# A decoder layer on one core: two loops written out, and four per-step copies replaced by reads in place

## The chip, the cores and the metric

The kernel runs on one core of a Trainium2 chip. The metric is device time in microseconds (us) of one execution, the median of several runs. Engines are named as in the profile: PE (TensorE matmuls), PEld (TensorE weight loads, which run ahead of the matmuls), DVE (VectorE), ACT (ScalarE), POOL (GpSimd), SP (SyncE, which issues the transfers).

## The reference

Two sequences of 1024 tokens with 256 channels go through a Mamba-2 mixer and a gated MLP, a cross attention over 77 context rows, and a second gated MLP with integer weights. After each of the three parts a layer norm follows. The two parts that the change touches are the state-space scan and the attention:

```
zxbcdt = einsum('bld,ed->ble', rmsnorm(u), in_proj_w);  z, xBC, dt = split(zxbcdt)
xBC = silu(causal_conv(xBC) + conv_b);  x, Bm, Cm = split(xBC)
dt = softplus(dt + dt_bias);  dA = exp(-exp(A_log) * dt)
def step(h, (dA_t, dt_t, B_t, x_t, C_t)):        # 8 heads of 64, state of 128
    h = h * dA_t + einsum('bh,bn,bhp->bhpn', dt_t, B_t, x_t)
    return h, einsum('bhpn,bn->bhp', h, C_t)
y = scan(step) + D * x;  mixer = rmsnorm(y * silu(z), ssm_norm_w) @ out_proj_w.T
...
q, k, v = x @ Wq.T + bq, ctx @ Wk.T + bk, ctx @ Wv.T + bv     # 16 heads of 16
cross = softmax(q @ k.T / 4) @ v @ Wo.T
```

## The kernel before, in words

There is no scheduler: each engine has its own hand-written program, and semaphores alone order them (`wait_ge` waits for a count, `then_inc` raises one). Tokens stand in 16 tiles of 128. Weights of the wide products are split into a high and a low part, so one product is three matmuls.

The order of the work is: input projection and convolution (to about 107 us in the profile), the scan (about 107 to 222 us), the first gated MLP (to about 336 us), queries and attention (to about 456 us), the second gated MLP (to the end).

**The scan** takes 16 steps, n = 0 to 15, alternating between the two sequences b = 0 and 1: step n works on chunk c of sequence b, with n = 2c + b and tile = 8b + c. In each step

- POOL spreads the 16 log decays of a tile over a 128x2048 triangle with one affine_select (`spread_decay`, L567). It first copies the 16 columns from `log_parts`, which lies in the tile `hs`, to a fixed place `a_step` in the tile `work` (L565). It also weighs the state input (`weigh_state`, L576) and multiplies the skip input (`skip_input`, L581).
- PE runs, in this order: `fill_intra` (L1585, 8 heads), `fill_decay` of the next step (four 512-column products, at the helper's line L1435), `fill_inter` of the next step (L1435), `fill_gain` (L1596), the transposes of the gated output (L1550), and `project_gated` of the step before (12 products of 256 columns, L1435).
- ACT copies the gated output's transpose (L801), the new state (L818), and the B and C tiles of the next step: `copy_cb` (L823) moves 128x256 from `cb`, in the tile `wide`, to `cb_step`, in the tile `work`. `fill_inter` and `fill_gain` read `cb_step` and wait for the semaphore `cb_copied`. Then come squares (L807), the drain of the projection (L813) and the exponential of the decays (`exp_decay`, L828).
- DVE sums, weighs and gates (L1156, L1172, L1164), decays y and the state (L1192, L1186) and masks the decays (`mask_decay`, L1179).

**The attention** takes 16 steps too. In step n PE transposes the probabilities of step n-2 (`transpose_prob`, L1738), forms the scores of step n (`scores`, L1765: 8 products of 154 columns on quarters of the array), transposes the output of step n-3 (L1776), weighs the values of step n-2 (L1753) and projects step n-3 (L1435). POOL copies the 128x256 queries of a step from `qT` to `q_step` (L675), both in `att_work`, two steps ahead; `scores` reads `q_step` and waits for `q_copied`. DVE takes maxima and differences (L1377, L1381), ACT the exponentials (L989) and the drains (L973, L965). Steps 0 and 1 of PE also form the queries of the third and fourth block of tokens: `queries` (L1435), with parts cut by ACT and DVE (L946, L1336).

**The loops.** On every compute engine both run through the helper `steps`: the first passes and the last are written out, the rest is a hardware loop over a register, whose body holds two steps. The scan has passes c = 1 to 6 in the loop (steps 2 to 13), the attention c = 2 to 7 (steps 4 to 15). In the loop a count that a wait needs is a register, worked out by an instruction of its own (REGISTER_ALU in the program, FUSED_REGOPS and ALU_OP in a trace). `wait_alone` is a guarded wait for such a count.

```python
def steps(engine, first, count, peeled=1, last=0):
    yield from range(first, first + peeled)
    with engine.Fori(first + peeled, count - last) as i:
        yield i
    yield from range(count - last, count)
```

Of the kernel before, what the change touches and what calls it, by code (L numbers as in the profile page):

```python
# [109 lines left out]
def steps(engine, first, count, peeled=1, last=0):  # L110


    yield from range(first, first + peeled)
    with engine.Fori(first + peeled, count - last) as i:
        yield i
    yield from range(count - last, count)


# [4 lines left out]


def wait_alone(engine, semaphore, count):


    if not isinstance(count, int):
        engine.compute_val(count)
        engine.wait_ge(semaphore, 1)  # L130
    engine.wait_ge(semaphore, count)


def decoder_program(nc, d):
# [8 lines left out]
    with ctx:  # L143
# [103 lines left out]
        cb_step = carve(work, at, BATCH, 2, P)  # L247
# [3 lines left out]
        a_step = carve(work, at, 2, SSM_HEADS)  # L251
# [32 lines left out]
        q_step = carve(att_work, at, BATCH, KD, P)  # L284
# [60 lines left out]
        a_copied, a_upper_ready = sem("a_copied"), sem("a_upper_ready")  # L345
        decay_filled, decay_ready, edges_ready = sem("decay_filled"), sem("decay_ready"), sem("edges_ready")
        edges_filled = sem("edges_filled")
        cb_copied, mask_ready = sem("cb_copied"), sem("mask_ready")
# [35 lines left out]
        q_filled, q_ready, q_copied = sem("q_filled"), sem("q_ready"), sem("q_copied")  # L384
# [45 lines left out]
        def holds(n, least, below=TILES):  # L430

            return not isinstance(n, int) or least <= n < below
# [13 lines left out]
        def _(sp):  # L446
# [36 lines left out]
            sp.wait_ge(cb_copied, TILES)  # L483
# [17 lines left out]
        def _(pool):  # L501
# [58 lines left out]
            def spread_decay(n, tile):  # L560
# [35 lines left out]
            for c in steps(pool, 0, CHUNKS, last=1):  # L596
# [98 lines left out]
        def _(act_e):  # L695
# [141 lines left out]
            copy_cb(0, step_of(0, 0)[1], 0)  # L837
            exp_decay(0)
            for c in steps(act_e, 0, CHUNKS, last=1):
                for b in range(BATCH):  # L840
# [6 lines left out]
                    if holds(n, 0, TILES - 1):  # L847
                        copy_cb(n + 1, step_after(c, b)[1], 1 - b)
# [127 lines left out]
            for c in steps(act_e, 0, CHUNKS, 2):  # L976
                for b in range(BATCH):
                    n, tile = step_of(c, b)
                    peeled = isinstance(n, int)
                    if not peeled or n >= 2:  # L980
                        drain_probT(n - 2, 0), drain_probT(n - 2, 1)
                    if not peeled or n >= 3:
                        drain_attT(n - 3)
                    if not peeled or n >= 2:
                        drain_probT(n - 2, 2)
# [5 lines left out]
                    if peeled and n == 0:  # L991
# [17 lines left out]
        def _(dve):  # L1009
# [157 lines left out]
            def weigh_input(n, tile):  # L1167

                need(dve, intra_filled, n)
                if holds(n, 1):  # L1170
                    need(dve, xw_ready, min(n, STATE_STEPS) if isinstance(n, int) else n)
# [31 lines left out]
            for c in steps(dve, 0, CHUNKS, last=1):  # L1203
# [162 lines left out]
            for c in steps(dve, 0, CHUNKS, 2):  # L1366
                for b in range(BATCH):
# [16 lines left out]
                    if peeled and n == 0:  # L1384
                        query_hT_low(3)
# [522 lines left out]
```

## Time and profile before

| | |
|---|---|
| runs (3) | 572.29, 576.12 and 578.91 us, median 576.12 us |
| profiled execution, its own time | 571.57 us |
| its span, first to last instruction | 569.4 us |
| mean granted TensorE clock | 0.961 |
| busy: PE, PEld, DVE, ACT, POOL | 512.7, 433.8, 361.4, 267.8, 208.9 us |

The span is one execution taken by the hardware profiler; the 2.17 us between it and the execution's own time lie around it. A matmul's listed length covers its way through the array, so neighbours overlap; what a series of matmuls costs is read from start to start. Busy shares are averages over stages with different limits, so the change is read in the two stages that it touches.

### The profile page before, as it was taken

How to read it: one execution, taken by the hardware profiler on the slowest of the kernel's cores; microseconds unless marked ns; L12 is line 12 of the kernel's file. 1: busy time of each engine (PE TensorE's matmuls, PEld its weight loads, DVE VectorE, ACT ScalarE, POOL GpSimd, SP SyncE). 2: the span in 40 equal slices, each digit the busy share in tenths (PEclk: the TensorE clock that was granted, in tenths of full speed). 3: DMA queues.
4: the chain of work that ended last, by engine and by line, in shares of the span. 5: the costliest groups of instructions: out<-in, count | busy, mean ns of one | idle time of the engine just before them, and what ended most of it. 6: DMA issues, size and time to landing. Idle time of an engine off the chain costs nothing.

```text
span 569.4 us, 9212 instructions
## 1 busy us (share of the span) xinstructions
PE 512.7 (90%) x3190; PEld 433.8 (76%) x3190; DVE 361.4 (63%) x655; ACT 267.8 (47%) x529; POOL 208.9 (37%) x195
## 2 busy tenths in 40 slices
PE   4879998799999984997999979799999989999994
PEld 3758886578788773876777868689899778888974
DVE  3798989658877876634745334677787555465333
ACT  4766767635545537431435042766656343323130
POOL 2250000566777634481646370120000024334161
PEclk9979999789999997896999999999999999999998
DMA  8600000000000006000000000000000000010111
GB/s 293 183 8 1 1 1 0 2 1 2 0 0 0 0 19 240 0 1 1 1 0 1 0 1 1 1 2 0 0 0 0 0 1 2 0 38 2 37 38 37
DMA packets 11880, 13.01 MB, mean 23 GB/s; under 512 B 5450, under 2 KB 10058, under 8 KB 11594
## 3 DMA queue, kind: packets, MB, share of 16 engines
q1 hardware_dynamic: 11850, 12.62, 6.9%
q8 instruction: 18, 0.29, 0.2%
q14 instruction: 12, 0.10, 0.1%
HBM read 10.35 MB, written 2.26 MB: 22 GB/s over the span
## 4 chain that ended last, share of the span: by engine, by line
PE 78%; DVE 8%; ACT 6%; issue 4%; POOL 2%; DMA 1%; SPq 0%; POOLq 0%; ACTq 0%; DVEq 0%
PE psum L1435 43%; PE psum L1621 12%; PE psum L1753 6%; PE psum L1585 5%; PE psum L1738 3%; DVE work L1102 2%; PE psum L1596 2%; PE psum L1765 2%; PE psum L1665 1%; PE psum L1550 1%; PE psum L1474 1%; POOL act_low L631 1%; DMA wide<-in_wv 1%; ACT square_junk_late L863 1%; ACT wide L701 1%
## 5 line engine op out<-in xcount | busy, mean ns | idle before, releaser
L631 POOL TENSOR_TENSOR act_low<-mlp_work,act_high 128x512 fp32r<-128x512 f32 (+1 forms) x48 | 66.6, 1392 | 106.9 <-ACT act_high L903 106.4
L1300 DVE TENSOR_TENSOR mlp_work<-mlp_work,psum 128x512 f32<-128x512 f32 x44 | 30.1, 687 | 66.6 <-PE psum L1435 53.1
L1621 PE MATMUL psum<-down_high,act_high 128*128 128x256 f32 x192 | 58.7, 306 | 10.4 <-DVE mlp_work L1269 5.2
L903 ACT CAST act_high<-mlp_work 128x512 fp32r<-128x512 f32 (+1 forms) x48 | 29.7, 618 | 63.8 <-PE psum L1621 57.7
L1621 PE MATMUL psum<-down_low,act_high 128*128 128x256 f32 x192 | 56.0, 291 | 0.0
L1621 PE MATMUL psum<-down_high,act_low 128*128 128x256 f32 x192 | 55.2, 287 | 0.0
L895 ACT ACTIVATE mlp_work<-psum 128x512 f32<-128x512 f32 (+1 forms) x48 | 28.4, 596 | 50.0 <-PE psum L1435 49.8
L1102 DVE SCALAR_TENSOR_TENSOR work<-work,vec 128x512 f32<-128x512 f32 x72 | 50.4, 769 | 0.0
L1621 PEld LDWEIGHTS psum<-down_high,act_high 128*128 128x128 f32 x192 | 37.5, 196 | 16.1 <-issue 7.2
L1269 DVE TENSOR_TENSOR mlp_work<-psum,stream 128x256 f32<-128x256 f32 x32 | 13.5, 422 | 44.7 <-PE psum L1621 44.6
L1621 PEld LDWEIGHTS psum<-down_low,act_high 128*128 128x128 f32 x192 | 37.8, 197 | 0.2
L1621 PEld LDWEIGHTS psum<-down_high,act_low 128*128 128x128 f32 x192 | 37.7, 196 | 0.0
L1753 PEld LDWEIGHTS psum<-values,att_work 128*128 128x128 f32 (+1 forms) x320 | 37.0, 192 | 0.7 <-ACT att_work L973 0.7
L1753 PE MATMUL psum<-values,att_work 128*128 128x51 f32 (+2 forms) x320 | 37.4, 274 | 0.0
L1435 PE MATMUL psum<-parts,win_high 128*128 128x512 f32 x112 | 35.3, 396 | 1.6 <-DVE parts L1049 1.6
L567 POOL TENSOR_SCALAR_AFFINE_SELECT parts<-work 128x2048 fp32r<-128x2048 f32 x16 | 35.6, 2228 | 1.9
L1377 DVE TENSOR_REDUCE att_work<-psum 128x8 f32<-128x616 f32 x32 | 25.4, 794 | 16.6 <-PE psum L1765 16.6
L1585 PE MATMUL psum<-work 128*128 128x64 f32 x256 | 30.8, 274 | 3.0 <-DVE work L1179 3.0
L1585 PEld LDWEIGHTS psum<-work 128*128 128x128 f32 x256 | 30.1, 193 | 4.0 <-DVE work L1179 4.0
L565 POOL COPY work<-hs 128x16 f32 (+1 forms) x16 | 7.3, 456 | 69.7 <-PE psum L1435 69.7
L1435 PE MATMUL psum<-hT_parts,mlp_gu_high 128*128 128x512 f32 x88 | 29.8, 422 | 2.7 <-DVE hT_parts L1049 1.4
L989 ACT ACTIVATE att_work<-att_work 128x616 f32<-128x616 f32 x32 | 22.8, 717 | 19.4 <-DVE att_work L1381 19.4
(190 smaller groups left out, 1343.5 us busy)
## 6 DMA issues: line engine op xcount, KB each, us to landing
stream<-in_x SPq DMA_DIRECT2D x4, 512.0 KB, 8.2
late<-in_ffn_gu SPq DMA_DIRECT2D x1, 1536.0 KB, 8.4
out<-mlp_work SPq DMA_DIRECT2D x3, 512.0 KB, 2.9
mlp_gu<-in_mlp_gu SPq DMA_DIRECT2D x1, 1408.0 KB, 11.0
wide<-in_win SPq DMA_DIRECT2D x2, 512.0 KB, 6.6
late<-in_mlp_down SPq DMA_DIRECT2D x1, 768.0 KB, 4.3
late<-in_ffn_down SPq DMA_DIRECT2D x1, 768.0 KB, 9.8
wide<-in_wout SPq DMA_DIRECT2D x1, 512.0 KB, 9.1
```

Of the source, the lines that this page charges most:

```text
L567: nc.gpsimd.affine_select(out=a_upper.rearrange("p a h t -> p (a h) t"), in_=per_head(a_step.rearrange("p a h -> p (a h)"), P), compare_op ...
L631: nc.gpsimd.tensor_tensor(act_low[0:rows, m, :], act[0:rows, m % 2, :], act_high[0:rows, m, :].bitcast(f32), ALU.subtract).then_inc(p.act_ ...
L895: nc.scalar.activation(silu_gate[0:rows, m % 2, :], bank(2 + 2 * (m % 2))[0:rows], ACT.Silu) \
L903: nc.scalar.copy(act_high[0:rows, m, :], act[0:rows, m % 2, :]).then_inc(p.act_high_ready, 1)
L989: nc.scalar.activation(prob[:, b, heads, :], prob[:, b, heads, :], ACT.Exp, scale=float(HD) ** -0.5) \
L1102: nc.vector.scalar_tensor_tensor(conv[:, m + u, :], raw[:, m + u, k:k + BLOCK], conv_w[:, conv_place[m + u], k:k + 1], conv[:, m + u, :], ...
L1300: nc.vector.tensor_tensor(act[:, m % 2, :], silu_gate[:, m % 2, :], bank(3 + 2 * (m % 2)), ALU.mult) \
L1377: nc.vector.tensor_reduce(top, scores, AX.X, ALU.max).then_inc(max_ready, 1)
L1435: last = nc.tensor.matmul(out, lhsT, rhs, start=k == 0, stop=k == len(pairs) - 1)
L1585: last = nc.tensor.matmul(y_bank(b)[:, h * HEAD_DIM:(h + 1) * HEAD_DIM], decay[:, h, :], xdt[:, h, :], start=starts, stop=True, skip_group ...
L1621: last = nc.tensor.matmul(out, lhsT, rhs, start=ms[0] == 0 and k == 0, stop=ms[-1] == PAIRS - 1 and k == len(triples) - 1)
L1753: last = nc.tensor.matmul(bank(6)[:, at:at + count * VW], probT[0:rows, j, :], values[b][0:rows, j, 0:count, :].rearrange("p h e -> p (h e)"),
```

## The change

Both loops are written out for every step on all engines, and `steps` and `wait_alone` go. The registers that held counts become constants. Four copies go with their buffers and semaphores: `a_step` (POOL, 16 columns), `cb_step` (ACT, 128x256), `q_step` (POOL, 128x256). Their readers take `log_parts`, `cb` and `qT` in place, at the tile's own columns. `scores` waits for the queries themselves (`q_ready`). On POOL the split of the second MLP's down weights (`down_low_part`, L637) stands ahead of the place where the attention's copies were. SP's transfers of the late weights no longer wait for `cb_copied`. The buffers that stay move up in `work` and `att_work`.

```diff
-def steps(engine, first, count, peeled=1, last=0):
...
-        cb_step = carve(work, at, BATCH, 2, P)
...
-        a_step = carve(work, at, 2, SSM_HEADS)
...
-        q_step = carve(att_work, at, BATCH, KD, P)
...
             sp.wait_ge(xd_ready, TILES)
-            sp.wait_ge(cb_copied, TILES)
...
                 need(pool, decay_filled, n)
-                nc.gpsimd.tensor_copy(a_step, log_parts[:, tile]).then_inc(a_copied, 1)
-                wait_alone(pool, a_copied, n + 1)
                 nc.gpsimd.affine_select(out=a_upper.rearrange("p a h t -> p (a h) t"),
-                                        in_=per_head(a_step.rearrange("p a h -> p (a h)"), P), compare_op=ALU.is_ge,
+                                        in_=per_head(log_parts[:, tile].rearrange("p a h -> p (a h)"), P), compare_op=ALU.is_ge,
...
-            pool.wait_ge(q_ready, KD * 2)
-            for c in steps(pool, 0, CHUNKS, 2):
-                for b in range(BATCH):
-                    n, tile = step_of(c, b)
-                    need(pool, scores_filled, 2 * (n - 1))
-                    nc.gpsimd.tensor_copy(q_step[:, b], qT[:, :, bass.ds(tile * P, P)]).then_inc(q_copied, 1)
-                if isinstance(c, int) and c == 1:
-                    pool.wait_ge(q_ready, KD * BLOCKS)
-                    down_low_part(ffn, ffn_down)
+            down_low_part(ffn, ffn_down)
...
-            def copy_cb(n, tile, b):
-
-                need(act_e, gain_filled, n - 1)
-                nc.scalar.copy(cb_step[:, b], cb[:, tile]).then_inc(cb_copied, 1)
...
-            for c in steps(act_e, 0, CHUNKS, last=1):
+            for c in range(CHUNKS):
...
-                    if holds(n, 0, TILES - 1):
-                        copy_cb(n + 1, step_after(c, b)[1], 1 - b)
...
-            def fill_inter(n, b):
+            def fill_inter(n, tile, b):
-                pe.wait_ge(cb_copied, n + 1)
                 pe.wait_ge(state_copied, n - 1)
                 pe.wait_ge(y_summed, n - 1)
-                product(y_bank(b), [(cb_step[:, b, 0, :], state[:, b].rearrange("p h e -> p (h e)"))]) \
+                product(y_bank(b), [(cb[:, tile, 0, :], state[:, b].rearrange("p h e -> p (h e)"))]) \
...
-                nc.tensor.matmul(state_bank(b), cb_step[:, b, 1, :], xw.rearrange("p h e -> p (h e)"),
+                nc.tensor.matmul(state_bank(b), cb[:, tile, 1, :], xw.rearrange("p h e -> p (h e)"),
...
-            def scores(n, b):
-                pe.wait_ge(q_copied, n + 1)
+            def scores(n, tile, b):
+                pe.wait_ge(q_ready, KD * (QUERY_ORDER.index(tile // BLOCK_TILES) + 1))
                 need(pe, shifted, 2 * n)
...
-                                                q_step[rows, b, half, :],
+                                                qT[rows, half, tile * P:(tile + 1) * P],
...
-            for c in steps(pe, 0, CHUNKS, 2):
+            for c in range(CHUNKS):
```

POOL around the scan's loop, before: the last written-out step, the jump into the loop and the start of its body (`work` holds `a_step`, `parts` the triangle).

```order
L565 COPY work<-hs 128x16 [waits decay_filled]
L567 AFFINE_SELECT parts<-work 128x2048 [waits a_copied]
L581 TENSOR_TENSOR work<-wide,vec 128x512 [waits gated_ready]
L114 UNCONDITIONAL_BRANCH
L114 ISA
L576 ISA [waits gain_filled,xdt_ready]
L576 TENSOR_TENSOR work<-work 128x512
L122 REGISTER_ALU
L565 ISA [waits decay_filled]
L565 COPY work<-hs 128x16
L129 REGISTER_ALU
L567 AFFINE_SELECT parts<-work 128x2048 [waits a_copied]
```

The same place now, where the lines are those of the changed kernel (L542 is the affine_select, L556 `skip_input`, L551 `weigh_state`).

```order
L542 AFFINE_SELECT parts<-hs 128x2048 [waits decay_filled]
L556 TENSOR_TENSOR work<-wide,vec 128x512 [waits gated_ready]
L551 TENSOR_TENSOR work<-work 128x512 [waits gain_filled,xdt_ready]
L542 AFFINE_SELECT parts<-hs 128x2048 [waits decay_filled]
L556 TENSOR_TENSOR work<-wide,vec 128x512 [waits gated_ready]
```

The affine_select reads `hs` itself and waits for `decay_filled` alone; jump and register instructions are gone.

PE in a step of the scan's loop, before (`work` holds `cb_step`, the state and the masked decays; L1562 works out a count).

```order
L1585 MATMUL psum<-work 128x64 x7
L1562 REGISTER_ALU
L1435 MATMUL psum<-parts,later_high 128x512 [waits mask_ready,a_upper_ready]
L1435 MATMUL psum<-parts,later_high 128x512 x3
L1435 MATMUL psum<-work 128x512 [waits y_summed,state_copied,cb_copied]
L1596 MATMUL psum<-work 128x512 [waits state_decayed,xw_ready,cb_copied]
L1550 MATMUL psum<-con,work 128x128 [waits gatedT_split,gated_ready]
```

The same step now (L1541, L1392, L1551 and L1507 are the lines L1585, L1435, L1596 and L1550 of before).

```order
L1541 MATMUL psum<-work 128x64 x7
L1392 MATMUL psum<-parts,later_high 128x512 [waits mask_ready,a_upper_ready]
L1392 MATMUL psum<-parts,later_high 128x512 x3
L1392 MATMUL psum<-work,wide 128x512 [waits y_summed,state_copied]
L1551 MATMUL psum<-work,wide 128x512 [waits state_decayed,xw_ready]
L1507 MATMUL psum<-con,work 128x128 [waits gatedT_split,gated_ready]
```

The matmuls stand in the same order. Two take their weights from `wide`, where `cb` lies, and lost one wait each; the register instruction is gone.

## Rows read from the trace of the kernel before

**Rows 1.** Busy time by stage: length, each engine's busy us (instructions), PEclk, DMA share

```profile
127.00:202.00 75.00, 75.00 (x484) 60.85 (x483) 57.93 (x84) 39.22 (x84) 56.06 (x49) 1.00 0.00 0
376.00:442.00 66.00, 66.00 (x648) 60.21 (x647) 50.61 (x88) 39.02 (x75) 4.19 (x11) 1.00 0.00 0
```

**Rows 2.** Chain of waits at the start of scan steps 2, 3 and 4: start, length, piece

```profile
127.21 1.73 PE psum L1585 x16
...
133.45 1.73 PE psum L1585 x16
...
139.69 1.73 PE psum L1585 x16
```

**Rows 3.** Chain of waits at the start of attention steps 3, 4 and 5

```profile
373.92 0.91 PE psum L1738 x8
...
379.24 0.87 PE psum L1738 x8
...
384.54 0.87 PE psum L1738 x8
```

**Rows 4.** The three copies by source line: ns min/median/max, first and last start

```profile
L823 ACT COPY work<-wide x16: 396/418/419, 111.1 to 203.1; 128x256 f32 x12, 128x256 f32<-128x256 f32 x4
L565 POOL COPY work<-hs x16: 197/365/2002, 105.5 to 198.7; 128x16 f32 x12, 128x16 f32<-128x16 f32 x4
L675 POOL COPY att_work<-att_work x16: 390/400/401, 356.7 to 428.7; 128x256 f32 x12, 128x256 f32<-128x256 f32 x4
```

**Rows 5.** Timeline of one scan step: start, length, engine, line, [idle before]

```profile
155.31 0.69 DVE L1164 TENSOR_TENSOR work<-work,wide 128x512 f32<-128x512 f32 x1
...
156.05 0.14 PEld L1550 LDWEIGHTS psum<-con,work 128*128 128x128 f32 x1 [0.29 <-DVE work L1164]
156.43 0.60 PE L1550 MATMUL psum<-con,work 128*128 128x128 f32 x4
```

**Rows 6.** Timeline of the scan's entry

```profile
107.58 2.01 POOL L567 TENSOR_SCALAR_AFFINE_SELECT parts<-work 128x2048 fp32r<-128x2048 f32 x1
108.20 1.25 ACT L764 COPY wide<-psum 128x512 f32<-128x512 f32 x2
108.66 1.37 PE L1539 MATMUL psum<-work,con 128*128 128x128 f32 x6
...
109.74 2.04 PE L1435 MATMUL psum<-parts,later_high 128*128 128x512 f32 x4
...
111.15 0.40 ACT L823 COPY work<-wide 128x256 f32<-128x256 f32 x1
111.82 1.01 ACT L828 ACTIVATE psum<-psum 128x1024 f32<-128x1024 f32 x1 [0.28 <-PE psum L1435]
```

**Rows 7.** Timeline of the attention's entry

```profile
355.94 0.69 ACT L953 ACTIVATE att_work<-psum,vec 128x512 f32<-128x512 f32 x1 [0.72 <-PE psum L1435]
...
356.69 0.74 POOL L675 COPY att_work<-att_work 128x256 f32<-128x256 f32 x2 [4.85 <-ACT att_work L953]
357.14 1.29 DVE L1336 TENSOR_TENSOR hT_parts<-psum,hT_parts 128x512 fp32r<-128x512 f32 x2 [3.88 <-ACT hT_parts L946]
357.23 0.81 PE L1765 MATMUL psum<-keys,att_work 32*128 32x154 f32 x16 [0.46 <-POOL att_work L675]
...
358.48 0.73 PE L1435 MATMUL psum<-hT_parts,wq_high 128*128 128x512 f32 x2 [0.44 <-DVE hT_parts L1336]
```

**Rows 8.** Instruction transfers, first of 127 to 202, then of 470 to 510 us: packets, MB, share

```profile
q8 instruction: 1, 0.02, 0.1%
...
q8 instruction: 2, 0.03, 0.3%
```

**Rows 9.** Busy time of a straight stretch in the second MLP, columns as in rows 1

```profile
470.00:510.00 40.00, 40.00 (x229) 34.96 (x228) 23.71 (x56) 13.01 (x23) 16.47 (x16) 1.00 0.04 14
```

**Rows 10.** Instruction transfers of the whole span (the page's part 3)

```profile
q8 instruction: 18, 0.29, 0.2%
```

More of the change, by code:

```diff
@@ L107 @@
 CON_COLS = _at
-def steps(engine, first, count, peeled=1, last=0):
[L113 to L116, printed above, removed]
 def need(engine, semaphore, count):
@@ L430, in holds @@
         def holds(n, least, below=TILES):
-            return not isinstance(n, int) or least <= n < below
+            return least <= n < below
         STATE_STEPS = TILES - BATCH
@@ L974, in drain_probT @@
                     "p (k s) -> p k s", s=P)).then_inc(probT_ready, 1)
-            for c in steps(act_e, 0, CHUNKS, 2):
+            for c in range(CHUNKS):
                 for b in range(BATCH):
                     n, tile = step_of(c, b)
-                    peeled = isinstance(n, int)
-                    if not peeled or n >= 2:
+                    if n >= 2:
                         drain_probT(n - 2, 0), drain_probT(n - 2, 1)
-                    if not peeled or n >= 3:
+                    if n >= 3:
                         drain_attT(n - 3)
-                    if not peeled or n >= 2:
+                    if n >= 2:
                         drain_probT(n - 2, 2)
@@ L990, in _ @@
                             .then_inc(prob_ready, 1)
-                    if peeled and n == 0:
+                    if n == 0:
                         add_bias(3)
@@ L1202, in _ @@
             dve.wait_ge(edges_ready, 1)
-            for c in steps(dve, 0, CHUNKS, last=1):
+            for c in range(CHUNKS):
                 for b in range(BATCH):
@@ L1364, in cross_sum @@
                     .then_inc(cross_summed, 1)
-            for c in steps(dve, 0, CHUNKS, 2):
+            for c in range(CHUNKS):
                 for b in range(BATCH):
                     n, tile = step_of(c, b)
-                    peeled = isinstance(n, int)
                     for half in range(2):
@@ L1383, in _ @@
                             top.unsqueeze(3).broadcast_to([P, 2, GROUP_HEADS, CTX]), ALU.subtract).then_inc(shifted, 1)
-                    if peeled and n == 0:
+                    if n == 0:
                         query_hT_low(3)
-                    if not peeled or n >= 2:
+                    if n >= 2:
                         normalize(n - 2)
-                    if not peeled or n >= 3:
+                    if n >= 3:
                         cross_sum(n - 3, step_of(c - 1, 0)[1] if b else step_of(c - 2, 1)[1])
@@ L1580, in fill_intra @@
                 pe.wait_ge(xdt_ready, n + 1)
-                starts = isinstance(n, int) and n < BATCH
+                starts = n < BATCH
                 if not starts:
@@ L1587, in fill_intra, with fill_gain @@
                 last.then_inc(intra_filled, 1)
-            def fill_gain(n, b):
-                pe.wait_ge(cb_copied, n + 1)
+            def fill_gain(n, tile, b):
                 pe.wait_ge(xw_ready, n + 1)
-                starts = isinstance(n, int) and n < BATCH
+                starts = n < BATCH
                 if not starts:
                     pe.wait_ge(state_decayed, n - 1)
-                nc.tensor.matmul(state_bank(b), cb_step[:, b, 1, :], xw.rearrange("p h e -> p (h e)"),
+                nc.tensor.matmul(state_bank(b), cb[:, tile, 1, :], xw.rearrange("p h e -> p (h e)"),
                                  start=starts, stop=True, skip_group_check=not starts).then_inc(gain_filled, 1)
             fill_decay(0)
-            for c in steps(pe, 0, CHUNKS, last=1):
+            for c in range(CHUNKS):
                 for b in range(BATCH):
```

37 lines of the change are left out of this document (15 added, 22 removed).

## The prediction

> **What bounds the kernel now.** I read the busy time by stage first, because the change touches two stages only. From 127 to 202 us, the steady part of the scan, PE is busy 75.00 of 75.00 us, while ACT has 39.22 and POOL 56.06. From 376 to 442 us, the steady part of the attention, it is busy 66.00 of 66.00 us, with ACT at 39.02 and POOL at 4.19 [rows 1]. The clock column reads 1.00 in both, so PE runs at the higher of its two levels and has nothing to win there.
>
> "Busy" alone could hide small gaps, since listed matmuls overlap. So I read the chain of waits next. In the scan it names PE pieces only, and step 2 begins at 127.21, step 3 at 133.45, step 4 at 139.69 us: 6.24 us each [rows 2]. Between step 2 and step 3 nothing but straight code is passed; between step 3 and step 4 lies the jump back to the loop's start. Both take 6.24 us, so the jump costs PE nothing. In the attention, step 3 is written out in the kernel before and step 4 is the loop's first: 379.24 - 373.92 = 5.32 us and 384.54 - 379.24 = 5.30 us [rows 3]. There the kernel before has already made the comparison of straight code with looped code, and they agree within 0.02 us.
>
> Last I looked at who waits for the copies. Their own rows give lengths [rows 4], but in neither steady part does PE wait for one. The tightest partner of PE in the scan is DVE: the gate multiplication L1164 ends at 155.31 + 0.69 = 156.00, the weight load of the transposes comes at 156.05, and the matmul begins at 156.43, when the products before it have gone through [rows 5]. DVE touches none of the copies.
>
> **The change part by part.** All sums are made against the profiled execution: 571.57 us, with a span of 569.4 and 2.17 around it. It is 4.55 us below the median of the runs shown (576.12), so a saving is worked out there and then taken off the median.
>
> *ACT's copy of B and C* goes 16 times at 0.418 us, 6.7 us of ACT [rows 4]. In the loop ACT is busy 39.22 of 75.00 us [rows 1], and the copy for a step is made in the step before; PE's own stream hides it. At the entry it stands at 111.15 to 111.55, and the exponential behind it begins at 111.82, having waited 0.28 us for PE [rows 6]. It is covered there too. Price: 0; with that cover gone it would be 0.40 us at the entry.
>
> *POOL's copy of the decays* goes 16 times, median 0.365 us, the first one 2.00 [rows 4]. In the loop the triangle is needed by PE one step later than POOL writes it, and POOL has 75.00 - 56.06 us free. At the entry it could matter: the triangle ends at 107.58 + 2.01 = 109.59, and PE's first decay product starts at 109.74. Two others are as late: ACT's last token copy, for which that product waits as well, ends at 108.20 + 1.25 = 109.45, and PE's own products at L1539 occupy it until about 110.03 by their listed length [rows 6]. So the triangle may come 2 us earlier and PE starts at most 109.59 - 109.45 = 0.14 us earlier. I take 0, since PE's own stream is the nearest row; the ends are 0 and 0.14 saved.
>
> *POOL's copy of the queries* goes 16 times at 0.40 us, 6.4 us of POOL, two steps ahead of their use [rows 4]. One is on PE's path: at the entry the first scores stand 0.46 us behind it. But the next product, L1435 at 358.48, waited 0.44 us for DVE's second cut (L1336, 357.14 + 1.29 = 358.43) [rows 7]. That cut hangs on ACT and on transposes that PE made before the scores. The scores start 0.46 us earlier, and PE waits 0.9 us for DVE in place of 0.44. Price: 0, at best 0.46 saved if DVE's work came earlier too, which nothing here moves.
>
> *Loops written out.* The register instructions, jumps and register waits go on four engines. PE's price is 0 by the two comparisons above. On ACT, DVE and POOL they stand on engines with slack. In exchange PE's instructions have to be brought in. In the straight stretch from 470 to 510 us PE ran 229 + 228 matmuls and weight loads [rows 9], and two transfers brought it 2 x 16 KB [rows 8] (0.29 MB in 18 packets is 16 KB each [rows 10]): some 72 bytes for each. A scan step has 484 / (75.00 / 6.24) = 40 products and an attention step 648 / (66.00 / 5.30) = 52 [rows 1]. Each loop made six passes over a body of two steps, so ten more steps of each are written out now: 10 x (40 + 52) = 920 products and as many loads, 1840 x 72 bytes = 132 KB, about 8 more transfers. In the stretch of rows 9 PE was busy 40.00 of 40.00 us with two of them underneath, so I take 0 for each. The other end: 0.2% of 16 engines x 569.4 us over 18 packets is about 1.0 us each, 8 us in all if PE stood still for every one.
>
> *Waits that move.* `scores` now waits for the queries' bias at ACT directly. Behind that wait on PE stand the two query products of steps 0 and 1. PE has a wait for the first two blocks made ahead of step 0 already, and steps 0 and 1 need no more than these, so nothing new is queued. `down_low_part` on POOL keeps its place in time: it waits for ACT's cut of the same weights. SP's late transfers wait for the last gated tile, as before, which is later than any copy. Price: 0.
>
> *The memory reads.* The two scan products take weights of the same 128x128 shape from another tile, the scores theirs from another part of the same one. The trace shows no weights read from `cb`. The nearest row is a weight load of that shape, 0.14 us [rows 5]. Were the new ones twice as slow, 29 products of two loads each would need 58 x 0.14 = 8 us more of PEld, which has 75.00 - 60.85 us free [rows 1]; faster ones would free a path that PE doesn't wait for. I take 0, and 0 is near both ends. The affine_select reads the same 16 columns from `hs` in place of `work`, and POOL has room for a slower one.
>
> Sum: 0, with about 0.6 us to be saved at the entries at best. I take 0.1 us, which leaves 571.5 us for the profiled execution and 576.0 against the median.
>
> **The rivals.**
>
> *The copies are on the path after all* (faster). If 14 of the ACT copies and 14 of the query copies set a step's length, 14 x 0.418 + 14 x 0.40 = 11.5 us go, and the time is 564.6. For it speaks only that waits for `cb_copied` and `q_copied` stand right in front of PE's products. Against it: PE without a gap, in both stages.
>
> *The jumps cost* (faster). Each loop has five jumps back, ten in all; at the 1.0 us of one instruction transfer that would be 10 us, giving 566.1. Against it: 6.24 us with the jump and without, and one transfer of this queue in the 75 us of the scan's loop, where five jumps lie [rows 8]. The Trainium skill ("Runtime: NRT & Kernel Launch", Instruction fetch mechanics) says that a taken branch to code outside a two-page window stalls the engine for a fetch, and that kernels therefore prefer full unrolling; by that rule this rival would be the forecast. The trace does not bear it out for these loops.
>
> *Instructions come late* (slower). The written-out attention is denser than any straight stretch that I can point to: 648 products in 66 us against 229 in 40, so about 20 products and loads, 1.4 KB, in each us, so one transfer every 12 us or so. If each of the 8 transfers left PE standing for its 1.0 us, the time is 584.1. It decides as soon as the engine reaches the end of what it holds before the next piece has landed. For it: only the loops of before, which need almost no transfers, run at this density for long. Against it: 12 us are long beside 1.0.
>
> *The change doesn't do what it says*: the copies are gone in the program by its rows, so this has no case of its own.
>
> **How the numbers follow.** The forecast, no change worth naming, gets 0.79. The two faster rivals get 0.06 and 0.05, the slower one 0.10. A measurement of this kernel can tell about 1% (5.8 us) from no change; the three runs before span 6.6 us. Both faster rivals are beyond -1%, the slower one is beyond +1%. The likeliest case has a range of its own: 3.8 us below and 2.8 us above the median among runs of one kernel, and 0.6 us for the entries, so about 571.5 to 579. A rival that pays half its price lands near 580 or 571, and half prices are likelier than whole ones; the range, 569 to 583, takes these in with the spread of the runs, and leaves out the whole prices.
>
> **What would show it.** In the profile after, the two stretches should again have PE busy throughout, scan steps 6.24 us apart and attention steps 5.30 us. ACT should lose about 6.7 us of busy time, POOL about 14 (15 x 0.365 + 2.00 of decays, 16 x 0.40 of queries), and the span nothing. At the entry of the attention the 0.46 us in front of the scores should be gone and the wait in front of the query products grown to about 0.9. Queue q8 should show about 26 packets in place of 18. I am wrong if steps are shorter (then something in the loop held PE back that the trace hides), or if PE shows waits that no engine explains, some 12 us apart.

## The result and the profile after

| | runs | median us | from, to us |
|---|---|---|---|
| kernel before | 6 | 572.76 | 570.62, 578.91 |
| changed kernel | 6 | 598.25 | 594.54, 599.20 |

The ratio is 1.0445, with a 95% interval of 1.0407 to 1.0483. The changed kernel is slower by 4.5%, and the forecast (576.0, range 569 to 583) missed it. Ratios leave out executions that took over 1.5% more than the fastest of their own kernel; some experiments below have such ones. The profiled execution took 599.01 us, with a span of 597.3; before it was 569.4. So 27.9 us have to be found.

First the busy time by stage, with the columns of [rows 1], for the steady part of the scan and of the attention in the changed kernel:

```profile
127.00:202.00 75.00, 62.80 (x393) 48.45 (x392) 64.25 (x67) 28.47 (x58) 42.83 (x30) 1.00 0.00 1
405.00:455.00 50.00, 50.00 (x487) 45.52 (x487) 38.23 (x68) 29.49 (x56) 0.00 (x0) 1.00 0.01 2
```

The attention is as before, PE without a gap. In the scan PE is now idle for 12.2 of 75 us, and DVE is busy for 64.25, although the change took nothing from DVE and gave it nothing. The chain of waits says where, for one scan step and the start of the next (start, length, piece; "issue" is time without a wait that the profile shows):

```profile
146.91 0.59 ACT gatedT_high L768
...
147.57 0.57 issue
148.14 0.49 DVE psum L1150
...
148.76 0.66 DVE work L1114
149.42 0.60 DVE work L1130
150.01 2.42 DVE work L1122
...
152.48 0.66 PE psum L1507 x4
153.13 1.41 PE psum L1392 x12
...
154.62 0.59 ACT gatedT_high L768
```

In [rows 2] the chain named PE alone, 6.24 us a step. Now a step is a circle through four instructions of DVE (L1150, L1114, L1130, L1122), through PE and ACT, 154.62 - 146.91 = 7.71 us long. Its largest piece is the gate multiplication (L1122, L1164 before), which took 0.69 us [rows 5]. The timeline of the same step, with DVE, POOL and the transposes of PE:

```profile
149.33 0.68 DVE L1130 TENSOR_TENSOR work<-wide,dt 128x512 f32<-128x512 f32 x1
...
149.60 2.27 POOL L542 TENSOR_SCALAR_AFFINE_SELECT parts<-hs 128x2048 fp32r<-128x2048 f32 x1 [2.75 <-PE psum L1392]
...
149.93 2.49 DVE L1122 TENSOR_TENSOR work<-work,wide 128x512 f32<-128x512 f32 x1
...
152.48 0.66 PE L1507 MATMUL psum<-con,work 128*128 128x128 f32 x4 [1.23 <-DVE work L1122]
```

The spreading of the decays (the affine_select, L542) starts 0.33 us ahead of the gate multiplication, and the gate doesn't end until the spreading has. In the kernel before, the copy of the decays (L565) stood between the decay product and the spreading. In the step of [rows 5] POOL's timeline reads:

```profile
155.05 0.40 POOL L565 COPY work<-hs 128x16 f32 x1 [1.45 <-PE psum L1435]
155.59 2.27 POOL L567 TENSOR_SCALAR_AFFINE_SELECT parts<-work 128x2048 fp32r<-128x2048 f32 x1
```

The spreading starts 0.28 us behind the gate there, and 0.54 us behind the copy. These 0.54 us had kept the order. PE's waits in the changed kernel count what follows from the other order (us in total, times, longest):

```profile
PE psum L1507 <- DVE work L1122: 17.4, 14, 1.5
```

Thirteen of them, of 1.1 to 1.2 us, follow a gate of 2.49 us. The longest stands behind the last gate of the scan, where the kernel before waits 1.5 us too.

The rest of what the prediction named. Three copy instructions a step are gone, and not the four of the title. On the page ACT is busy for 4.2 us less and POOL for 12.9, where about 6.7 and 14 were foretold; ACT's listed instructions overlap, so its copies were not all busy time of their own. The attention's steps, in the chain, are 5.30 and 5.29 us apart as in [rows 3]:

```profile
417.69 0.87 PE psum L1693 x8
...
422.99 0.87 PE psum L1693 x8
...
428.28 0.87 PE psum L1693 x8
```

At the attention's entry the scores (L1720) have lost the 0.46 us in front of them, and the query product behind them waits 0.79 us for DVE's cut where it waited 0.44 [rows 7]. The timeline of PE there:

```profile
381.53 0.81 PE L1720 MATMUL psum<-keys,att_work 32*128 32x154 f32 x16
383.12 0.73 PE L1392 MATMUL psum<-hT_parts,wq_high 128*128 128x512 f32 x2 [0.79 <-DVE hT_parts L1294]
```

The transfers of instructions went from 18 [rows 10] to 26, by the page's part on queues (packets, MB, share):

```profile
q8 instruction: 26, 0.43, 0.3%
```

At the scan's entry the spreading fell into DVE's convolution (L1060, L1102 before). That took 5.81 us for six instructions, where five of 0.66 us from start to start and a last of 0.75 make 4.06. The first decay product came at 111.73, against 109.74 in [rows 6]. Counted from the convolution's start it came after 8.77 us in place of 6.35. Of these 2.4 us the convolution has 1.75; the rest are PE's 14 products in between, which took 2.91 us from start to start in place of 2.23, at a granted clock of 0.50 in place of 0.79. The timeline of the entry, first the convolution before, then the changed kernel:

```profile
103.39 4.06 DVE L1102 SCALAR_TENSOR_TENSOR work<-work,vec 128x512 f32<-128x512 f32 x6
...
102.96 5.81 DVE L1060 SCALAR_TENSOR_TENSOR work<-work,vec 128x512 f32<-128x512 f32 x6
...
103.47 2.10 POOL L542 TENSOR_SCALAR_AFFINE_SELECT parts<-hs 128x2048 fp32r<-128x2048 f32 x1 [45.83 <-PE psum L1392]
...
111.73 1.20 PE L1392 MATMUL psum<-parts,later_high 128*128 128x512 f32 x2
```

**The sum.** The gate marks the steps. The first one starts at 117.81 us before and at 120.42 after, the last at 210.33 and 232.08. Between the two lie 92.52 us before and 111.66 after, 19.1 more. Not every gate was held: the page's part on groups of instructions (busy us, mean ns of one) has

```profile
L1122 DVE TENSOR_TENSOR work<-work,wide 128x512 f32<-128x512 f32 x16 | 34.4, 2153 | 0.0
```

and 34.4 is 13 x 2.49 + 3 x 0.69. 13 steps x (7.71 - 6.24) = 19.1 us agrees. The first gate comes 2.6 us later, which is the entry: 2.0 us up to the first decay product and 0.6 behind it. The first DVE instruction behind the scan starts at 210.94 us before and at 232.68 after, 21.74 later, which is both together. From there to an instruction near the second MLP's start, the kernel before takes 245.47 us and the changed one 251.59, 6.12 more, at a lower clock. Busy time and clock of that stretch, before:

```profile
210.94:456.41 245.47, 220.86 (x1532) 189.72 (x1532) 144.30 (x260) 112.97 (x221) 76.96 (x69) 0.95 0.04 16
```

and after:

```profile
232.68:484.27 251.59, 226.00 (x1532) 193.97 (x1532) 143.81 (x260) 113.31 (x221) 71.60 (x53) 0.93 0.04 16
```

### The profile page after: what moved, and what is told of

Read it like the earlier page. It is cut to its first block, busy times and chain, and to the rows that moved or that the text cites. A ratio compares the mean times of both kernels' runs of the same rounds, so it can differ in the third digit from the quotient of the medians.

```text
span 597.3 us, 8625 instructions
## 1 busy us (share of the span) xinstructions
PE 520.9 (87%) x3190; PEld 437.2 (73%) x3190; DVE 387.6 (65%) x655; ACT 263.6 (44%) x513; POOL 196.0 (33%) x163
## 4 chain that ended last, share of the span: by engine, by line
PE 67%; DVE 17%; ACT 7%; issue 6%; POOL 1%; DMA 1%; SPq 0%; DVEq 0%; ACTq 0%; POOLq 0%
PE psum L1392 37%; PE psum L1576 12%; PE psum L1708 6%; DVE work L1122 5%; PE psum L1693 3%; DVE work L1060 2%; PE psum L1507 2%; PE psum L1720 2%; DVE work L1114 1%; DVE work L1130 1%; PE psum L1541 1%; PE psum L1620 1%; PE psum L1431 1%; ACT gatedT_high L768 1%; DVE psum L1150 1%
## 5 line engine op out<-in xcount | busy, mean ns | idle before, releaser
L542 POOL TENSOR_SCALAR_AFFINE_SELECT parts<-hs 128x2048 fp32r<-128x2048 f32 x16 | 35.6, 2223 | 85.2 <-PE psum L1392 85.2
L1060 DVE SCALAR_TENSOR_TENSOR work<-work,vec 128x512 f32<-128x512 f32 x72 | 52.1, 791 | 0.0
L1708 PEld LDWEIGHTS psum<-values,att_work 128*128 128x128 f32 (+1 forms) x320 | 38.4, 197 | 0.7 <-ACT att_work L932 0.7
L1708 PE MATMUL psum<-values,att_work 128*128 128x51 f32 (+2 forms) x320 | 38.7, 279 | 0.0
L1392 PE MATMUL psum<-parts,win_high 128*128 128x512 f32 x112 | 36.4, 407 | 1.6 <-DVE parts L1007 1.6
L768 ACT CAST gatedT_high<-psum 128x512 fp32r<-128x512 f32 x16 | 9.4, 586 | 61.2 <-PE psum L1392 59.6
L1122 DVE TENSOR_TENSOR work<-work,wide 128x512 f32<-128x512 f32 x16 | 34.4, 2153 | 0.0
L1541 PE MATMUL psum<-work 128*128 128x64 f32 x256 | 31.7, 278 | 2.4 <-DVE work L1137 2.4
L1541 PEld LDWEIGHTS psum<-work 128*128 128x128 f32 x256 | 31.0, 198 | 3.4 <-DVE work L1137 3.4
L1392 PE MATMUL psum<-hT_parts,mlp_gu_high 128*128 128x512 f32 x88 | 28.9, 410 | 3.5 <-issue 2.1
```

What stands on the lines that cost most here:

```text
L1060: nc.vector.scalar_tensor_tensor(conv[:, m + u, :], raw[:, m + u, k:k + BLOCK], conv_w[:, conv_place[m + u], k:k + 1], conv[:, m + u, :], ...
L1122: nc.vector.tensor_tensor(gated, xd.rearrange("p h e -> p (h e)"), zs[:, tile, :], ALU.mult) \
L1392: last = nc.tensor.matmul(out, lhsT, rhs, start=k == 0, stop=k == len(pairs) - 1)
L1541: last = nc.tensor.matmul(y_bank(b)[:, h * HEAD_DIM:(h + 1) * HEAD_DIM], decay[:, h, :], xdt[:, h, :], start=starts, stop=True, skip_group ...
L1708: last = nc.tensor.matmul(bank(6)[:, at:at + count * VW], probT[0:rows, j, :], values[b][0:rows, j, 0:count, :].rearrange("p h e -> p (h e)"),
```

## The experiments

The theory: POOL's spreading and DVE's gate multiplication shut each other out, and the copy had put them in the harmless order. The rivals: the written-out code costs the time; the products that read B, C and the queries in place do; the spreading is harmful because it reads its columns in place. Each ratio is to executions of the kernel before that were taken beside the experiment.

**1. The copy of the decays back, all else as changed.**

```diff
                 need(pool, decay_filled, n)
+                nc.gpsimd.tensor_copy(a_step, log_parts[:, tile]).then_inc(a_copied, 1)
+                pool.wait_ge(a_copied, n + 1)
                 nc.gpsimd.affine_select(...
-                                        in_=per_head(log_parts[:, tile]...
+                                        in_=per_head(a_step...
```

> The changed kernel with one thing undone: POOL copies the 16 decay columns to a_step again, waits for its own copy, and spreads from there. Loops stay written out, B, C and queries stay read in place. Theory (the copy had kept POOL's spreading behind DVE's gate multiplication, which has to wait where the spreading comes first): gate multiplication back from 2.49 to 0.69 us, scan steps 6.24 us in place of 7.71, first decay product back at about 109.7 us, total 570 to 575 us. Rival (written-out code, or the products that read B, C and queries in place, cost the time, and the gate's 2.49 us only mirrors it): steps stay at 7.7 us, total 595 to 600 us.

Measured: 571.17 us (10 runs), ratio to the kernel before 0.9948 (0.9916 to 0.9980). The gate is back at 0.69 us. The timeline shows the order of the kernel before, the spreading (L545) behind the gate (L1125). DVE first:

```profile
149.44 0.69 DVE L1125 TENSOR_TENSOR work<-work,wide 128x512 f32<-128x512 f32 x1
```

and POOL, where the copy starts every 6.24 us:

```profile
149.10 0.48 POOL L543 COPY work<-hs 128x16 f32<-128x16 f32 x1 [1.33 <-PE psum L1395]
149.66 2.34 POOL L545 TENSOR_SCALAR_AFFINE_SELECT parts<-work 128x2048 fp32r<-128x2048 f32 x1
...
155.34 0.48 POOL L543 COPY work<-hs 128x16 f32<-128x16 f32 x1 [1.33 <-PE psum L1395]
```

One copy of 16 columns gives all of the loss back. Written-out code and the reads of B, C and queries are out as causes.

**2. The kernel before, with nothing but the copy's place changed.** The copy goes ahead of the wait for the decay product, into two buffers in turn.

```diff
+                nc.gpsimd.tensor_copy(a_step[:, b], log_parts[:, tile]).then_inc(a_copied, 1)
                 need(pool, decay_filled, n)
-                nc.gpsimd.tensor_copy(a_step, log_parts[:, tile]).then_inc(a_copied, 1)
                 wait_alone(pool, a_copied, n + 1)
```

> The kernel before, loops and all copies kept; only the copy of the decays is put ahead of POOL's wait for the decay product, into one of two places in turn, so that the spreading starts when that product is done and not 0.5 us later. Theory: the spreading now comes ahead of DVE's gate multiplication, which grows from 0.69 to about 2.4 us; steps 7.5 to 7.7 us, total 590 to 598 us; the entry stays as in the kernel before. Rival (loops written out or reads in place are the cause): steps stay at 6.24 us, total 570 to 577 us.

Measured: 592.08 us (4 runs, 586.90 to 597.89), ratio 1.0304 (1.0240 to 1.0368). Loops and every copy are there, and the loss too. The gate (DVE):

```profile
148.74 2.49 DVE L1164 TENSOR_TENSOR work<-work,wide 128x512 f32<-128x512 f32 x1
```

and the spreading (POOL), two steps in a row, 7.70 us apart:

```profile
148.55 2.14 POOL L567 TENSOR_SCALAR_AFFINE_SELECT parts<-work 128x2048 fp32r<-128x2048 f32 x1 [2.67 <-PE psum L1435]
...
156.25 2.13 POOL L567 TENSOR_SCALAR_AFFINE_SELECT parts<-work 128x2048 fp32r<-128x2048 f32 x1 [2.63 <-PE psum L1435]
```

The spreading reads its columns from `a_step` here, so reading them in place is no cause either. Being 0.19 us ahead is enough for the whole price of a step.

**3. The changed kernel with a wait in place of the copy.**

```diff
                 need(pool, decay_filled, n)
+                need(pool, gated_ready, n - 1)
```

> The changed kernel, no copy brought back; POOL's spreading for step n also waits until DVE's gate multiplication of step n-2 is done. Theory: the order is all that counts, so steps are 6.24 us again and the gate multiplication 0.69 us; the entry stays 2 us late, since nothing holds the first spreading there; total 572 to 577 us. Rival (the spreading is slow or harmful because it reads its columns in place, or code is fetched late): steps stay above 7 us, total above 590 us. A third way: the added wait makes the triangle late for PE, so steps between 6.3 and 7 us.

Measured: 574.58 us (10 runs), ratio 1.0011 (0.9970 to 1.0051). The gate (L1123) takes 0.68 us; the spreading starts when it is done and takes 2.01. DVE, then POOL:

```profile
155.03 0.68 DVE L1123 TENSOR_TENSOR work<-work,wide 128x512 f32<-128x512 f32 x1
...
155.85 2.01 POOL L543 TENSOR_SCALAR_AFFINE_SELECT parts<-hs 128x2048 fp32r<-128x2048 f32 x1 [1.87 <-DVE work L1123]
```

PE is busy for 75.00 of 75.00 us in the stretch of [rows 1] again. So the order is what counts, and the triangle doesn't become late.

**4. A fill that reads nothing in place of the spreading.**

```diff
-                nc.gpsimd.affine_select(out=a_upper...
+                nc.gpsimd.memset(a_upper....bitcast(f32), 0.0).then_inc(a_upper_ready, 1)
```

> The changed kernel with POOL's spreading replaced by a fill with zeros of the same 128x2048 places, which writes and reads nothing; this leaves out the decays, so the values are not the reference's. If it is POOL's reading that shuts DVE's two-operand instructions out: gate multiplication 0.69 us, convolution instructions at the entry back at about 0.67 us each, steps 6.24 us, total 570 to 574 us. If any POOL instruction, a writing one too, shuts DVE out: gate multiplication 2 us or more, steps above 7.4 us, total 592 to 600 us.

Measured: 571.62 us (1 run). The fill starts 0.34 us ahead of the gate and runs through it, and the gate takes 0.69 us. DVE:

```profile
150.94 0.69 DVE L1119 TENSOR_TENSOR work<-work,wide 128x512 f32<-128x512 f32 x1
```

POOL:

```profile
150.60 1.81 POOL L542 MEMSET parts<- 128x2048 f32 x1 [2.42 <-PE psum L1389]
```

So an instruction of POOL that only writes doesn't shut the gate out, although it is as early as the spreading was. The fill is 0.46 us shorter than the spreading, but that is no reason for a gate that doesn't wait at all. At the entry the fill ran inside the convolution, and neither grew (1.80 and 4.06 us). The fill is another kind of instruction, too. But three kinds that read were seen to collide: the spreading, the copy [rows 4], and the skip multiplication (L581), which took 1.56 us in place of 1.04 beside DVE's weighing at the entry of the kernel before. So it is POOL's reading that counts.

**5. The gate with one operand from PSUM.**

```diff
-                nc.vector.tensor_tensor(gated, xd..., zs[:, tile, :], ALU.mult)
+                nc.vector.tensor_tensor(gated, y_bank(n % BATCH), zs[:, tile, :], ALU.mult)
...
             def fill_inter(n, tile, b):
-                pe.wait_ge(y_summed, n - 1)
+                pe.wait_ge(gated_ready, n - 1)
```

> The changed kernel, in which DVE's gate multiplication takes its first operand from PSUM, where the products lie, and not from SBUF; this leaves out the skip input (D times x), so the values are not the reference's. POOL's spreading stays where the change put it. If a DVE instruction is shut out only where both its operands come from SBUF: gate multiplication 0.69 us although the spreading runs, steps 6.24 us, the convolution at the entry still about 1.75 us longer, total 572 to 578 us. If any DVE instruction that reads SBUF is shut out: gate multiplication above 2 us, total above 590 us.

The second part of the edit lets PE's next product into that bank wait for the gate, which now reads it.

Measured: 568.79 us (1 run), below the expected 572 to 578. The spreading ran from 149.13 to 151.41, and inside it the gate took 0.68 us. The timelines show the entry first and then a step. DVE:

```profile
107.33 1.86 DVE L1064 TENSOR_SCALAR work<-work,con 128x6 f32<-128x6 f32 x1
...
149.46 0.68 DVE L1122 TENSOR_TENSOR work<-psum,wide 128x512 f32<-128x512 f32 x1
```

POOL:

```profile
105.22 3.94 POOL L542 TENSOR_SCALAR_AFFINE_SELECT parts<-hs 128x2048 fp32r<-128x2048 f32 x1 [47.35 <-PE psum L1392]
...
149.13 2.28 POOL L542 TENSOR_SCALAR_AFFINE_SELECT parts<-hs 128x2048 fp32r<-128x2048 f32 x1 [1.95 <-PE psum L1392]
```

So for the gate it takes both: POOL's spreading, which reads SBUF, and two operands of its own there. The entry missed its expectation. The same code that had lengthened the convolution in the changed kernel's profile left it at 4.06 us here; the spreading waited instead (3.94 us), and then held a tiny instruction of DVE (L1064, 1.86 us in place of 0.23). More on that in experiment 7.

**6. The gate ahead of the input weighing.**

```diff
+                    gate_y(n, tile)
                     if holds(n, 0, TILES - 1):
                         weigh_input(n + 1, after_tile)
-                    gate_y(n, tile)
```

> The changed kernel with two DVE instructions exchanged: the gate multiplication goes ahead of the input weighing, so it starts at about 149.33 us of a step like that of the trace, 0.27 us before the decay product ends at 149.60 and POOL's spreading can start. Both have two operands in SBUF. Theory: whichever is under way keeps the other out, so the gate takes 0.69 us. For the weighing behind it there are two ways. (a) The spreading, which has been waiting, goes next: the weighing takes about 2.4 us, DVE needs 4.8 + 1.8 us in a step, and steps are 6.3 to 6.9 us, total 574 to 586 us. (b) DVE goes on without a gap, as with the convolution at the entry of the kernel before, and the spreading waits for both: steps 6.24 us, total 572 to 577 us. Rival (the time is lost wherever the spreading starts this early, whatever DVE's order): steps stay at 7.7 us, total 594 to 600 us.

Measured: 595.01 us (4 runs), ratio 1.0355 (1.0277 to 1.0433). Way (a) happened: in the timeline of DVE the gate (L1122) is free and the weighing (L1130) pays:

```profile
146.62 0.69 DVE L1122 TENSOR_TENSOR work<-work,wide 128x512 f32<-128x512 f32 x1
147.23 2.49 DVE L1130 TENSOR_TENSOR work<-wide,dt 128x512 f32<-128x512 f32 x1
```

But the price was mis-sized: steps are 7.64 us, and not 6.3 to 6.9, and the total lies in the rival's range. (Ten weighings were held. In three other steps the granted clock fell to between 0.82 and 0.86, the spreading came behind the weighing, and the weighing took 0.69 us; those steps took 7.86 to 8.02 us.) I had added up DVE's busy time. What counts is the circle, which the chain of waits shows:

```profile
122.96 0.70 DVE work L1114
...
124.29 0.55 DVE work L1130
124.84 1.86 issue
126.70 0.69 DVE psum L1144
127.39 1.13 DVE work L1137
128.52 0.04 issue
128.57 2.01 PE psum L1541 x16
```

Sum, gate, weighing, decay of y, mask, the next step's products, sum: the 1.86 us that the trace puts down to "issue" are the held weighing. Without them the circle takes 7.64 - 1.86 = 5.78 us, and PE's own stream hides 6.24 - 5.78 = 0.46 us, no more. In the changed kernel the other circle takes 7.71 - (2.42 - 0.60) = 5.89 us without the stall, with 0.35 us of room. Whichever of the two multiplications is shut out, 1.4 to 1.5 us of its 1.8 reach the step.

**7. The entry alone.** The first spreading waits for the last convolution instruction; the steps stay as changed.

```diff
+            pool.wait_ge(taps_done, TAPS * CONV_TILES * BLOCKS)
             spread_decay(0, step_of(0, 0)[1])
```

> The changed kernel with one wait added at the entry: POOL's first spreading waits until DVE's last convolution instruction is done. Theory: the convolution takes 0.67 us each again, the first decay product comes 2 us earlier against the rest than in the changed kernel; the steps stay at 7.7 us; total 590 to 597 us, lower than the changed kernel by 2 us at equal clock. Rival (the entry's 2 us are lost for another reason): no difference, 594 to 600 us.

Measured: 596.56 us (4 runs, 589.62 to 598.95), ratio 1.0417 (1.0343 to 1.0492). The convolution is at 4.06 us, and from its start to the first decay product it is 6.39 us, in place of 8.77 in the changed kernel and in experiment 3, where the first spreading doesn't wait either. In the trace the wait does what was foretold; the total can't tell, since the times overlap the changed kernel's 594.54 to 599.20. Two other things came out. The entry of the changed kernel went with the clock of the stretch ahead of it: from 98.5 to 103.4 us the granted clock was 1.00 in its profile and 0.65 in experiment 6, whose entry is the same code. At 1.00 PE's last input product released the spreading 0.5 us into the convolution, at 0.65 it did so 2.1 us into it, and then the convolution lost nothing. And this run's profiled execution had its 7.7 us steps (7.70 us from spreading to spreading) and a span of only 587.9 us, at a mean clock of 0.965. The stretch behind the scan, with the same ends as above:

```profile
231.13:474.92 243.79, 219.09 (x1532) 188.18 (x1532) 144.29 (x261) 113.12 (x221) 70.67 (x53) 0.96 0.04 16
```

It takes 243.79 us here, 1.7 less than in the kernel before. So slow steps can be had without the 6.12 us that the changed kernel lost behind the scan; these go with the granted clock. Experiment 3 is the reverse, with free gates and 250.15 us for the same stretch at a clock of 0.94. Yet the two are often seen together: of the 18 executions with held gates (the changed kernel, experiments 2, 6 and 7) 15 have a mean granted clock below 0.96, of the 59 of the kernel before beside the experiments 20. Whether the slow steps bring the lower clock on is not shown.

**8. Both waits, no copy.** Experiments 3 and 7 together.

> The changed kernel with both waits: POOL's spreading behind the gate multiplication of the step two before, and the first one behind the convolution. No copy comes back. Theory: steps 6.24 us, convolution 0.67 us each, first decay product at the same place as in the kernel before; total 570 to 573 us, a few tenths of a per cent below the kernel before. Rival (the copies or written-out code have a price of their own that the two waits don't return): 574 us or more.

Measured: 571.91 us (12 runs), ratio 1.0004 (0.9973 to 1.0036). The time is in the expected range, but not below the kernel before, which had 571.77 us beside it. In its profile the convolution took 4.06 us and the steps 6.24. Whether the entry's wait adds anything to that of experiment 3 can't be told from these intervals.

**9. The loops alone.** The kernel before, in which the helper yields every pass as a number.

```diff
 def steps(engine, first, count, peeled=1, last=0):
-    yield from range(first, first + peeled)
-    with engine.Fori(first + peeled, count - last) as i:
-        yield i
-    yield from range(count - last, count)
+    yield from range(first, count)
```

> The kernel before with both loops written out on all engines and nothing else: all copies, their buffers and their waits stay. The prediction's step 'jumps, register work and instruction transfers cost nothing': steps 6.24 us, transfers of queue q8 up from 18 to about 26, total within 0.5% of the kernel before. Rival from the prediction (the ten jumps cost 1 us each): 562 us. Rival (code is brought in late): 576 us or more. A third way: the register work between POOL's copy and its spreading goes, the spreading comes earlier, and the gate multiplication is shut out again: steps above 6.3 us.

Measured: 572.69 us (12 runs), ratio 0.9964 (0.9924 to 1.0004). The gate is at 0.69 us, PE is busy for 75.00 of 75.00 us, and q8 shows 26 packets: no difference. At the entry of this run's profile, with the copy (L561) in place, the convolution was lengthened as in the changed kernel. DVE, then POOL:

```profile
103.44 5.81 DVE L1098 SCALAR_TENSOR_TENSOR work<-work,vec 128x512 f32<-128x512 f32 x6
...
106.31 2.40 POOL L563 TENSOR_SCALAR_AFFINE_SELECT parts<-work 128x2048 fp32r<-128x2048 f32 x1
```

Its first decay product came 8.58 us behind the convolution's start. So the entry's loss needs no missing copy.

**10. Experiment 1 again**, the same kernel.

> The changed kernel with POOL's copy of the decays put back, the same kernel as in the first experiment, once more, to see whether it is really a few tenths of a per cent below the kernel before. If its three saved parts (loops, copy of B and C, copy of the queries) are worth 0.4 to 0.6 us at the attention's entry and a little around, the ratio is 0.993 to 1.000 again and its interval ends below 1; if the first result was the clock's scatter, the interval holds 1.

Measured: 572.43 us (12 runs), ratio 0.9987 (0.9945 to 1.0029). The interval holds 1, so the 0.5% of experiment 1 isn't borne out. No version here is shown to beat the kernel before.

## Why the prediction was wrong

*The step that failed* is "POOL's copy of the decays", priced at 0 because POOL had 75.00 - 56.06 us free and the triangle is needed a step later. Both were so, and neither was the question. The triangle's early start was booked as harmless or as a small gain; what an earlier spreading collides with was not asked. The prediction's own signs of being wrong were shorter steps, or waits of PE that no engine explains; neither came, for the steps are longer and the wait has DVE's name. The sentence "DVE touches none of the copies" was true of the copy's data and missed what the copy did: it held the spreading back by 0.54 us, behind the one DVE instruction for which PE waits most closely. The same paragraph on PE's "tightest partner" had that instruction in hand, with 0.05 us between its end and the transposes' weight load [rows 5].

What it cost: the spreading moved from 0.28 us behind the gate to 0.33 us ahead of it, the gate grew by 1.80 us, the circle had 0.35 us of room, and 13 steps became 1.47 us longer: 19.1 us of the 27.9. Experiments 1 to 3 show this from both sides. 2.6 us more are the entry, where experiment 9 lost the same in its convolution with the copy in place. Some 6 us are the granted clock of the stretch behind the scan, and experiment 7 has slow steps without them. Why all six runs of the changed kernel had a low mean clock (0.949 to 0.955) stays open.

*The sign was in the rows.* A copy of 16 columns took 0.197 us at its shortest, 0.365 at its median and 2.002 at the scan's entry [rows 4], where DVE ran its convolution. A POOL instruction that takes ten times its own length beside a busy DVE points to a wait for DVE, and what shuts out in one direction may do so in the other. I read that row for its lengths and not for its spread. The Trainium skill says it outright ("SBUF — State Buffer", Who interferes with whom): a DVE instruction with two SBUF inputs contends with a GpSimd instruction that reads SBUF, not with one that only writes it, and "Issue order, not op shape, decides who blocks." Experiment 4 (0.69 us beside a fill) and experiment 5 (0.68 us with one operand from PSUM) bear out both halves here, experiment 2 the part on order. By that rule this would have been the rival on the slow side: a gate behind a spreading of 2.0 us in each step where the spreading comes first, which the trace shows 13 times.

*What held.* Loops written out: 0 for PE, by experiment 9; the eight more transfers of instructions came (18 to 26) and cost nothing that shows. ACT's copy of B and C and POOL's copy of the queries: 0, since experiments 1 and 10, without them, lie beside the kernel before. The rule that the prediction weighed, that a taken branch to code outside a two-page window stalls for a fetch (the Trainium skill, "Runtime: NRT & Kernel Launch", Instruction fetch mechanics), shows no price in these loops: 0.9964 without the jumps, with 1 inside the interval, and one transfer of instructions in the 75 us in which five jumps lie [rows 8]. The attention: 5.30 us a step and the 0.46 us turned into a longer wait for DVE, 0.79 us against the 0.9 foretold. *What held only in part* is the scan's entry, put at 0 to 0.14 us saved: in the profiled execution the first decay product came 2 us later, in those of experiments 5 and 6 the spreading waited out the convolution at no cost to it, behind a stretch at a lower granted clock, and in that of experiment 9 the copy was there and the convolution lost 1.75 us all the same.

The range had room for late instructions and not for this, because all its rivals were taken from what the change removes or adds (copies, jumps, code) and none from what the removed copy had stood in front of.

## What to carry to other kernels

A cheap instruction in front of a long one is also a delay, and taking it out moves the long one: before pricing it at nothing, list which instructions of other engines lie in the next microsecond, and whether they run beside the long one at full speed in the trace. An instruction whose times spread (0.2, 0.4 and 2.0 us for one and the same copy) can show such a collision before the change does. And an engine's free time is no measure of what a stall costs; that is the room in the tightest circle of dependences, here 0.35 us in a step of 6.24.

## What was not expected of the hardware

Which of two waiting instructions goes next isn't settled here. In the changed kernel and in experiment 6 POOL got in after the DVE instruction under way, though another stood ready behind it. At the entry of experiments 1, 5 and 6 POOL's first instruction waited through the rest of a convolution of DVE, 1.9 us in experiment 5, with DVE instructions starting in between. In experiment 9 it came no later into the convolution than there, and was done after 0.8 us. And a DVE instruction with one tensor as its operand, L1064 on 128x6 elements, was held as well: 1.86 us in experiment 5, against 0.23 where the spreading wasn't running.
